# Edge sums of a graph layer: a one-hot comparison of 512 columns split into four of 128 with a scalar per partition

### What does this kernel compute?

```python
def _hconv(x, src, dst, ew, w1, b1, w2, b2, g, b):
    h = jax.nn.relu(x @ w1 + b1)
    msg = ew[:, None] * h[src]
    agg = jax.ops.segment_sum(msg, dst, num_segments=x.shape[0])
    h = agg @ w2 + b2
    return jax.nn.relu(_bn(h, g, b))
...
h = _hconv(x, src, dst, hyperedge_weight, c1_w1, c1_b1, ...)
h = jax.nn.relu(_bn(h, bn1_g, bn1_b))
h = _hconv(h, src, dst, hyperedge_weight, c2_w1, c2_b1, ...)
h = _bn(h, bn2_g, bn2_b)
return jax.nn.relu(h + residual)
```

### Which lines change?

The comparison of a group, one VectorE instruction on 512 columns with both operands broadcast (`tensor_tensor`), becomes four `tensor_scalar` instructions of 128 columns, each with the edge's node as a scalar per partition. For the visits of further tiles, the broadcast sum within the comparison (`scalar_tensor_tensor`) becomes a subtraction on the 4 keys of each partition into a small tile `rest`, a wait for it, and the same four comparisons. The semaphore is still raised by the last instruction alone.

```diff
@@ segment_sum @@
         msg = carve(free, 0, (RING * G, D))
         hot = carve(free, RING * G * D, (3, G, P))
+        rest = sb("rest", [P, G])
...
             def matrices(h, skip, s):
 
-                cols = c.iota[:][:, None, :].to_broadcast([P, G, P])
-                keys = edge[:, h, add_to, :][:, :, None].to_broadcast([P, G, P])
-                if skip is None:
-                    ins = dve.tensor_tensor(hot[:, s], cols, keys, ALU.is_equal)
-                else:
-                    ins = dve.scalar_tensor_tensor(hot[:, s], cols, c.first[:, bass.ds(skip, 1)], keys, ALU.add, ALU.is_equal)
+                keys = edge[:, h, add_to, :]
+                if skip is not None:
+                    chain(dve, dve.tensor_scalar(rest[:], keys, c.first[:, bass.ds(skip, 1)], None, ALU.subtract), v)
+                    keys = rest[:]
+                for j in range(G):
+                    ins = dve.tensor_scalar(hot[:, s, j, :], c.iota[:], keys[:, j:j + 1], None, ALU.is_equal)
                 ins.then_inc(hot_ready[s], 1)
```

### What does the profiler show before the change?

One profiled execution on the slowest core, in us unless ns is written; L12 is line 12 of the kernel. 1 busy time (PEld: TensorE's weight loads), 2 busy tenths in 40 slices (PEclk: granted clock), 3 DMA queues, 4 the chain that ended last, 5 costly groups with the idle time before them and its releaser, 6 DMA issues. The chain is left out here.

```text
span 5399.2 us, 82603 instructions
## 1 busy us (share of the span) xinstructions
PE 3765.5 (70%) x19305; PEld 3205.1 (59%) x19306; DVE 2018.3 (37%) x5468; ACT 1956.4 (36%) x4823; POOL 3100.9 (57%) x2684
## 2 busy tenths in 40 slices
PE   3666666666657499999766666667556666665789
PEld 3555555555555388888655565666456566665567
DVE  5444444555547511111222222233422222234555
ACT  3222233333234222222343333333633333334543
POOL 5888888888840033333257777775177777772110
PEclk8787888888878799999877778888777777888899
DMA  8667666776670666666433333332233333331000
GB/s 247 88 88 88 88 88 88 88 88 88 87 186 25 171 185 184 186 184 185 118 103 102 103 102 101 102 102 78 65 102 102 102 103 102 101 102 34 24 17 25
DMA packets 373213, 569.87 MB, mean 106 GB/s; under 512 B 68039, under 2 KB 297099, under 8 KB 371188
## 3 DMA queue, kind: packets, MB, share of 16 engines
q0 software_dynamic: 210224, 344.84, 33.3%
q1 hardware_dynamic: 161652, 206.40, 12.3%
q10 hardware_dynamic: 1232, 17.43, 0.8%
HBM read 398.97 MB, written 169.49 MB: 105 GB/s over the span
## 5 line engine op out<-in xcount | busy, mean ns | idle before, releaser
L763 POOL DMA_INDIRECT A<-h_rows,segment_sum_idx x1568 | 1537.0, 980 | 698.4 <-issue 527.4
L800 PE MATMUL bank<-A 128*128 128x128 f32 x7808 | 1277.3, 336 | 765.3 <-PEq L70 764.5
L800 PEld LDWEIGHTS bank<-A 128*128 128x128 f32 x7808 | 1213.0, 247 | 829.8 <-issue 828.8
L448 POOL DMA_INDIRECT node_sums<-T,scattered_sum_idx x760 | 1180.4, 1553 | 240.5 <-issue 220.9
L779 ACT ACTIVATE A<-A,segment_sum_edge 128x256 f32<-128x256 f32 x1568 | 668.0, 496 | 1175.5 <-DMA A<-h_rows,segment_sum_idx 1175.5
L550 PE MATMUL bank<-X,T 128*128 x1952 | 621.0, 475 | 108.0 <-PEq L70 104.7
L544 PE MATMUL bank<-T 128*128 128x128 f32 x1952 | 347.6, 334 | 389.3 <-PEq L70 389.3
L828 DVE TENSOR_TENSOR T<-T,bank 128x256 f32 x488 | 204.8, 420 | 1102.3 <-DVEq L70 1097.4
L550 PEld LDWEIGHTS bank<-X,T 128*128 128x128 f32 x1952 | 454.7, 245 | 205.0 <-issue 131.0
L544 PEld LDWEIGHTS bank<-T 128*128 128x128 f32 x1952 | 307.3, 237 | 405.7 <-issue 401.2
L1641 POOL DMA_INDIRECT x_rows<-A,expert_ffn_ring_out x104 | 164.4, 1581 | 501.2 <-DMA x_rows<-A,expert_ffn_ring_out 260.3
(11 more groups left out here) (328 smaller groups left out, 4266.5 us busy)
## 6 DMA issues: line engine op xcount, KB each, us to landing
T<-in_L_ffn_W SPq DMA_DIRECT2D x52, 1024.0 KB
A<-in_L_ffn_W SPq DMA_DIRECT2D x52, 1024.0 KB
T<-src_lanes SPq DMA_DIRECT2D x196, 128.0 KB, 3.3
A<-h_rows,segment_sum_idx POOLq DMA_INDIRECT x1568
A<-node_sums SPq DMA_DIRECT2D x36, 512.0 KB, 6.5
node_sums<-A ACTq DMA_DIRECT2D x2, 6528.0 KB, 30.4
h_rows<-A SPq DMA_DIRECT2D x50, 256.0 KB, 2.1
node_sums<-T,scattered_sum_idx POOLq DMA_INDIRECT x784, 4.0
```

Of the source, the lines that this page charges most:

```text
L448: pool.indirect_dma_start(c.sum_dram[at % COPIES], bass.IndirectOffsetOnAxis(ap=idx[:, h % LR, j:j + 1], axis=0), msg[:, h % LR * G + j, : ...
L763: pool.indirect_dma_start(msg[:, h * G + j, :], None, c.h_dram, bass.IndirectOffsetOnAxis(ap=idx[:, h, j:j + 1], axis=0)).then_inc(landed[ ...
L800: mm = pe.matmul(acc[s][:, k * P:(k + 1) * P], msg[:, h * G + j, k * P:(k + 1) * P], hot[:, s, j, :], start=(j == 0), stop=(j == G - 1))
```

### How long did it take before?

| | |
|---|---|
| median of 3 runs | 5402.43 us (5399.56 to 5402.73) |
| the profiled execution | 5400.91 us, span 5399.2 us |
| PE busy | 3765.5 us (70%) |
| POOL (GpSimd) busy | 3100.9 us (57%) |
| DVE (VectorE) busy | 2018.3 us (37%) |
| ACT (ScalarE) busy | 1956.4 us (36%) |
| gathers of the edge sums | from 2739.7 to 4902.1 us, with other stages between the two sums |

### Faster or slower?

The kernel now needs 0.93% less time.

The changed kernel takes 5354.53 us (median of 6 runs, 5352.96 to 5355.92) against 5403.25 us of the kernel before on the same chip (6 runs, 5399.56 to 5412.53). The ratio is 0.9907, 95% interval 0.9894 to 0.9919: 48.7 us less. The profiled execution has a span of 5355.4 us against 5399.2.

The account below looks back on a forecast made before the run. The prediction took GpSimd's indirect gathers to bound the kernel. Delays removed, collisions left and cost at the ends summed to -53 + 7 + 1 = -45 us, giving 5357 us, range 5345 to 5380.

Parts of the forecast that it names:

- GpSimd is the bound, the other engines wait.: Both edge sums: 1568 indirect gathers one behind the other fill about 1003 us of each sum; TensorE, ScalarE, VectorE wait.
- 53 us of delays come from the comparison.: Edge sums: gathers average 34 ns over their median, 53 us over 1568, from colliding with the 512-column comparison reading two SBUF tensors.
- Short pieces free most of it and leave 5 to 10 us.: Edge sums: with one-tensor pieces a quarter as long, GpSimd regains most of 53 us; 5 to 10 us of collisions stay.
- VectorE pays 0.5 us more per comparison, off the path, 1 to 3 us at the ends.: Edge sums: about 0.5 us more VectorE time, 392 times, hidden by slack; only 1 to 3 us show at the ends.
- Strongest way to the other side: the pieces hold GpSimd for the whole batch, 5509 us.: Edge sums: back-to-back pieces block GpSimd throughout each batch, +0.27 us x 392 = +107 us, 5509 us; slower overall given 0.07.

### Why was the prediction right?

The main cause of the 48.7 us: GpSimd, which sets the pace of both edge sums with 1568 indirect gathers one behind the other, is no longer held up by VectorE. The old comparison read two SBUF tensors for 692 ns, and a gather that started inside it was held until about 0.13 us before its end (203 of the 238 that started so took over 960 ns). That had cost 53.7 us over the kernel (gathers' busy time 1537.0 us less 1568 x 0.946); now it costs 7.3. Point by point:

- *GpSimd is the bound, the other engines wait.* Right. The two sums shrank by 22.4 and 23.8 us, 46.2 together, and the gathers' busy time by 46.4.
- *53 us of delays come from the comparison.* Right, and shown from both sides. With that comparison done twice the delays grew to 125.5 us and the kernel took 5493.92 us, 92.6 more than before. With it as long as before, but one operand read from PSUM, the delays were 1.3 us and the kernel took 5344.16 us, 57 less. The Trainium skill says in "SBUF — State Buffer", section "Who interferes with whom", that a VectorE instruction with two SBUF inputs contends with a GpSimd instruction that reads SBUF, and one with at most one SBUF input outside the two-port modes does not; the three traces agree, if a gather that takes its indices from SBUF counts as such an instruction (gathers held up to 1466 ns with two, none of 280 held with one). But the same section also reports a probe in which `tensor_tensor` did not stall a DMA, and infers that making descriptors needs only the write side of the shared ports. For these indirect gathers that does not hold: a `tensor_tensor` with two SBUF inputs held them.
- *Short pieces free most of it and leave 5 to 10 us.* Right: 7.3 us. The prediction named two things at once, one SBUF tensor per piece and a quarter of the length, and didn't tell them apart. The runs did. The length is what this change lives on: four pieces that still read two SBUF tensors took 5359.2 us, 42 less than before, with 11.8 us of delays. The pieces of the change still hold gathers a little, although they read one tensor; with that tensor in PSUM the delay was gone, and the batch took 1.13 in place of 0.88 us. Why single-tensor pieces should hold gathers at all the prediction didn't say, so its 5 to 10 us were a guess that came out. The same section of the Trainium skill says that `tensor_scalar` can run in a mode that takes both port pairs and then contends; the two traces fit it.
- *VectorE pays 0.5 us more per comparison, off the path, 1 to 3 us at the ends.* The size was off, on the safe side: a batch takes 0.88 us, 0.18 more than the 0.69 of the one instruction, where some 1.2 was taken from the scatter loop, whose pieces do two operations with two scalars. The ends cost 1.9 + 0.2 us. That it is off the path holds only for small amounts: with the comparison that reads PSUM done twice, 410 us more of VectorE cost about 65 us, 42 behind the last gathers of the sums and some 25 in waits for free slots.
- *Strongest way to the other side: the pieces hold GpSimd for the whole batch, 5509 us.* It did not happen in either kind of piece: the longest gather that started inside a batch took 1040 ns after the change and 1104 with two inputs per piece. The first layer's scatters had said so beforehand: in the kernel before, 137 of them start inside batches of four similar pieces, with a median of 1543 ns and a longest of 1632. The price of 5509 us was not consistent in itself, though: it counted 392 batches, one per group, but the groups that reach into further tiles of nodes make it 488, and took 1.15 us for a batch that lasts 0.88. With both put right the same formula gives 107 us of delays against the 53.7 of before, about 5456 us.

The forecast was 45 us less; measured are 48.7 by the medians and 43.8 by the profiled spans. The 5 us between those two are scatter between runs: the profiled execution of the kernel before (5400.91 us) lies 2.3 us under its median, that of the changed kernel (5357.12 us) 2.6 us over its own.

### What carries over to other kernels?

Where GpSimd's indirect DMAs set the pace, compare their mean with their median: the excess times their number is what something holds up, and the timeline shows which VectorE instruction was running when the long ones started. Take the second SBUF operand of that instruction away (here: the constant operand into PSUM, 57 us) or cut it into short pieces (here 42 to 49 us). Added VectorE time is free only while the ring of slots has slack: 0.84 us more for each comparison held nothing up where few groups reached into further tiles of nodes, and cost some 65 us in the last part of each sum, where many do. So the shortest version that holds nothing up is the one to take; here that is the single comparison with one operand from PSUM (5344.16 us).

### What did the runs show of the hardware?

- A batch of back-to-back VectorE instructions does not hold GpSimd as one: with pieces 0.20 us apart (0.26 in part of those with two SBUF inputs) the longest gather that started inside a batch took 1040 and 1104 ns, with one instruction of 692 ns 1466 ns.
- `tensor_scalar` on 128 fp32 columns came every 0.20 us from SBUF and every 0.26 us from PSUM; `tensor_tensor` on 512 columns took 692 ns from either.
- A loop's code can grow until the engine seems to fetch it anew in each pass. With eight pieces per visit in place of four in VectorE's loop of seven groups, the instruction queue's transfers rose from 64 to 336, VectorE stood still for over 3 us at nearly each turn of the loop (54 of 56) and again 0.6 to 2.1 us in the middle of a batch pair, and the kernel took 5748.73 us instead of 5354.53. Doubling one instruction per visit had left the transfers at 63. The Trainium skill ("Runtime: NRT & Kernel Launch", section "Instruction fetch mechanics") says that a taken branch out of the two blocks of code on hand forces a fetch before the engine goes on; the gaps at the turn of the loop agree, with one or two transfers of the instruction queue inside each. The gaps add up to 271 us; that the fetches, and not the added VectorE time, make up most of the loss was not tried by itself.
